# Cross-attention and expert layer on eight cores: decay rows written on chip, and the generators' joins inside the first expert tile

## What was changed

The rows that the DMA put in place are written by the engines. Gate values are laid out on 128 partitions (both halves of the chunk, each value twice), a tile's exponents are two accumulating matmuls of 128x512 (mask, then rows), and products with 0/1 patterns make `el` and `er` block-diagonal: GpSimd copies the patterns and writes the gate rows, VectorE writes `er` from the running maxima. The patterns come from the identity (`row_picks`). The masks are loaded once (64 rows, one tile) and `vbd` of tile 0 is loaded earlier. The running sums of batch 1, which were interleaved with the heads of tile 0, follow the residual. The joins, the transpose and the first squaring go into tile 0 behind `hidden(0, 1)`, and the later squarings move back by one to two places. The variance's root for tiles 1 to 3 goes from GpSimd to ScalarE.

```diff
-            def decay_rows(i):
-
-                sp.wait_ge(s_fixed[i], 16 * 2)
-                sp.wait_ge(s_av, i + 1)
-                sp.dma_start(el[i][GATE_ROW:GATE_ROW + NH], av[i][:, :]).then_inc(s_rows[i], 16)
-                sp.wait_ge(s_least, i + 1)
-                for b in range(2):
-                    sp.dma_start(er[i][MAX_ROW + b:MAX_ROW + b + 1], least[i][:, S * b:S * b + S]
-                                 ).then_inc(s_rows[i], 16)
...
+            sp.dma_start(elm[0:S, :], el_in[0:S, 0]).then_inc(s_mask, 16)
+            sp.dma_start(erm[0:S], er_in[0:S, :, 0:C]).then_inc(s_mask, 16)
             sp.dma_start(gmat[:, :, :, :], gens).then_inc(s_gens, 16)
+            load_tiles(vbd, ctx_v, 0, s_v)
             load_tiles(cT, ctx_t, 1, s_c)
-            sp.dma_start(el[0][:, :, :], el_in[:, 0:NB[0]]).then_inc(s_fixed[0], 16)
-            sp.dma_start(er[0][:, :, :, :], er_in[:, :, 0:NB[0]]).then_inc(s_fixed[0], 16)
-            load_tiles(vbd, ctx_v, 0, s_v)
             sp.dma_start(w1f[:, :, :], w1).then_inc(s_w1, 16)
             sp.dma_start(prm[:, :], params).then_inc(s_params, 16)
-            decay_rows(0)
             load_tiles(vbd, ctx_v, 1, s_v)
             sp.dma_start(w2s[:, :, :], w2).then_inc(s_w2, 16)
-            decay_rows(1)
...
+                pool.wait_ge(s_picks, i + 1)
+                link(g.tensor_copy(er[i][0:HALF].rearrange("r h k s -> r (h k) s"), delta[i][0:HALF]
+                                   .rearrange("r h k -> r (h k)").unsqueeze(2).broadcast_to([HALF, NH * C, S])))
+                g.tensor_copy(el[HALF:P, t0:t1].rearrange("r t b s -> r (t b) s"),
+                              beta[i][HALF:P].rearrange("r t b -> r (t b)").unsqueeze(2).broadcast_to([HALF, NB[i], S])
+                              ).then_inc(s_fixed, 1)
+                pool.wait_ge(s_fixed, i + 1)
+
+            def gate_rows_of(t):
+
+                i = batch_of(t)
+                pool.wait_ge(s_av, i + 1)
+                g.tensor_tensor(el[0:HALF, t], av[i][0:HALF].unsqueeze(1).broadcast_to([HALF, 2, S]),
+                                beta[i][0:HALF, t - BATCHES[i][0]].unsqueeze(2).broadcast_to([HALF, 2, S]), ALU.mult
+                                ).then_inc(s_el, 1)
...
+            query_rstd_first()
+            fixed_rows(0)
+            gate_rows_of(0)
+            fixed_rows(1)
+            pool.wait_ge(s_least, 1)
             for i in (1, 0):
                 series_start(i)
+            g.memset(xbd[:, TILES // 2:TILES], 0.0).then_inc(s_zeros, 1)
             g.memset(wT[:, :], 0.0)
...
             for i in range(W1_PARTS):
                 weights_low(i)
+                if i == 1:
+                    for t in range(1, TILES):
+                        gate_rows_of(t)
...
+            query_rstd_later()
             exp_power(0)
             exp_transposed(0)
+            decay(0)
...
-            log_sigmoid(1)
             head_squares(0)
+            softplus_start(1)
+            softplus_end(1)
             head_rstd(0)
+            query_heads(1)
             weights_high(2)
+            norm_rstd(0)
+            least_normalizer(1)
             weights_high(3)
-            least_normalizer(1)
-            norm_rstd(0)
-            decay(1)
             act.wait_ge(s_params, 16)
             norm_t(0)
+            decay(1)
             decay(2)
             decay(3)
...
+            def row_picks():
+
+                n = link.mark(v.tensor_tensor(fold[:, :], ident[:, 0:S], ident[:, S:P], ALU.add))
+                link.need(n)
+                for i in range(len(NB)):
+                    r = NH * NB[i]
+                    v.tensor_tensor(headrow[i][:, :], fold[:, 0:r], fold[:, r:2 * r], ALU.add)
+                    n = link.mark(v.reduce_sum(pairs[i][:, :], fold[:, 0:2 * r].rearrange("p (x k) -> p x k", k=C), AX_X))
+                    link.need(n)
+                    v.reduce_sum(delta[i][:, :, :], headrow[i][:, :].rearrange("p (h t k) -> p h k t", h=NH, k=C), AX_X)
+                    v.reduce_sum(beta[i][:, :, :], pairs[i][:, :].rearrange("p (b h t) -> p t b h", b=2, h=NH), AX_X
+                                 ).then_inc(s_picks, 1)
...
+                for b in range(2):
+                    for j in range(2):
+                        rows, cols = slice(S * b, S * b + S), slice(NH * last * b, NH * last * (b + 1))
+                        ins = v.tensor_tensor(
+                            gtok[i][rows, j, :, cols].rearrange("p d (h n) -> p d n h", h=NH),
+                            bank[rows].rearrange("p (n q) -> p n q", n=last)[:, :, NH * j:NH * j + NH].unsqueeze(1)
+                            .broadcast_to([S, 2, last, NH]),
+                            bgate[rows, NH * j:NH * j + NH].unsqueeze(1).unsqueeze(1).broadcast_to([S, 2, last, NH]),
+                            ALU.add)
+                ins.then_inc(s_gtok, 1)
...
             def decay_rows(i):

-                v.tensor_scalar(least[i][:, :], mx[i][:, :], -1.0, None, ALU.mult).then_inc(s_least, 1)
+                dve.wait_ge(s_picks, i + 1)
+                v.scalar_tensor_tensor(
+                    out=er[i][HALF:P].rearrange("r h k s -> r (h k) s"),
+                    in0=mx[i][HALF:P].unsqueeze(1).broadcast_to([HALF, NH * C, S]), scalar=-1.0,
+                    in1=delta[i][HALF:P].rearrange("r h k -> r (h k)").unsqueeze(2).broadcast_to([HALF, NH * C, S]),
+                    op0=ALU.mult, op1=ALU.mult).then_inc(s_least, 1)
                 yield
                 v.tensor_tensor(mld[i][:, :], cum[i][:, :], mx[i][:, :], ALU.add).then_inc(s_mld, 1)
...
+            row_picks()
+            gate_bias(0)
             query_stats(1)
-            gate_bias(0)
-            query_norm(1)
             together(chain(running(0), decay_rows(0)))
-            query_norm(2)
-            query_norm(3)
-            for k in range(1, GROUP):
-                series_term(2, k)
-            for i in (1, 0):
-                for k in range(2, GROUP):
-                    series_term(i, k)
+            for t in range(1, TILES):
+                query_norm(t)
             decayed(0)
+            series_term(2, 1)
+            series_term(2, 2)
+            together(heads(0))
             gate_bias(1)
-            together(first_tile(), second_batch())
+            head_variance(0)
+            series_term(2, 3)
+            head_scale(0)
+            residual(0)
+            together(chain(running(1), decay_rows(1)))
             norm_stats(0)
-            exp_join(0)
+            series_term(1, 2)
+            norm_apply(0)
+            series_term(1, 3)
             half_gate_bias()
-            norm_apply(0)
-            series_transposed()
+            norm_low(0)
             decayed(1)
-            norm_low(0)
             together(first_expert(0))
-            exp_square(0)
+            exp_join(1)
             together(second_expert(0), heads(1))
             head_variance(1)
             for t in range(TILES):
                 u, w = t + 1, t + 2
                 if t == 0:
-                    exp_square(1)
+                    for k in range(2, GROUP):
+                        series_term(0, k)
+                    exp_join(0)
...
+                    rotation_first()
                 together(expert(t, 0))
                 if t == 1:
+                    rotation_product()
+                together(expert(t, 1))
+                if t == 0:
+                    series_transposed()
+                if t == 1:
                     rotation_gate()
-                together(expert(t, 1))
-                if t == 0:
-                    exp_square(2)
                 if u < TILES:
                     norm_stats(u)
+                if t == 0:
+                    exp_square(0)
...
             def gates_t(i):
                 pe.wait_ge(s_gtok, i + 1)
-                for j in range(2):
-                    ins = m.transpose(gate_rows(i, j), gtok[i][:, j].rearrange("p h n -> p (h n)"), ident[:, :])
+                pe.wait_ge(s_picks, 1)
+                for j in range(1, -1, -1):
+                    ins = m.matmul(gate_rows(i, j), gtok[i][:, j].rearrange("p d r -> p (d r)"), fold[:, :],
+                                   start=True, stop=True)
...
             def exponents(t):
                 i = batch_of(t)
                 bank = exponent_bank(t)
-                pe.wait_ge(s_rows[i], 16 * 3)
+                pe.wait_ge(s_mask, 16 * 2)
+                pe.wait_ge(s_mask_zeros, 1)
                 if t > 0:
                     pe.wait_ge(s_xqT, TILES)
                     pe.wait_ge(s_enm, 2)
                 after(pe, s_d, t - 1)
-                for k in range(C):
-                    n = C * (t - BATCHES[i][0]) + k
-                    ins = m.matmul(bank[:, 256 * k:256 * k + 256], el[i][:, n, :], er[i][:, :, n, :],
-                                   start=True, stop=True)
-                ins.then_inc(s_e, 1)
```

(198 more changed lines are left out.)

26 lines of the change are left out of this document (9 added, 17 removed).

## The computation

```python
x = x + mlstm(_layernorm(x), ctx, ctx, ...)      # x, ctx: (128, 64, 128), 4 heads
x = x + ffn(_layernorm(x), ...)

# mlstm
igate = concat([q, k, v]) @ ig_kernel + ig_bias
fgate = concat([q, k, v]) @ fg_kernel + fg_bias
cums = cumsum(log_sigmoid(fgate))
log_D = where(tril, cums_s - cums_t + igate_t, -inf)
max_log_D = max(log_D, over t)
D = exp(log_D - max_log_D)
C = (q_h @ k_h.T / sqrt(DH)) * D
normalizer = maximum(abs(C.sum(-1)), exp(-max_log_D))
h = (C / (normalizer + 1e-6)) @ v_h               # then normalised per head

# ffn
w_dense = softmax over the top 2 of xn @ moe_gate_w + moe_gate_b
moe = sum over 8 experts of w_dense * (gelu(xn @ ew1 + eb1) @ ew2 + eb2)
for i in range(3):
    moe = moe @ expm(gens[i])
gate = sigmoid(concat([gelu(xn @ abel_w + abel_b), moe]) @ gc_w + gc_b)
out = residual + abel * (1 - gate) + moe * gate
```

## Baseline

| | |
|---|---|
| median of 3 runs | 117.84 us (117.75 to 117.94) |
| the profiled execution | 118.0 us, span 116.1 us on the slowest core |
| spans of the eight cores | 114.0 to 116.1 us |
| busy share of the span | PE 89%, VectorE 65%, ScalarE 50%, GpSimd 41% |
| chain that ended last, by engine | PE 65%, VectorE 13%, DMA 9%, GpSimd 3% |
| transfers | 6.58 MB, done for the most part by 26 us |

### Its profile

How to read it: one execution, slowest core, us unless ns; L and a number is a source line. 1 busy time by engine, 2 the same in 40 slices (tenths; PEclk the granted TensorE clock), 3 DMA queues, 4 the chain that set the end, 5 groups by cost and what they waited for, 6 DMA issues and landing times.

```text
span 116.1 us, 2498 instructions; the slowest of 8 cores (114.0 to 116.1 us)
## 1 busy us (share of the span) xinstructions
PE 103.8 (89%) x825; PEld 95.5 (82%) x825; DVE 75.1 (65%) x288; ACT 58.4 (50%) x147; POOL 48.1 (41%) x87
## 2 busy tenths in 40 slices
PE   6859995199998999999999999999999999999850
PEld 6749594189596999799999969999899999999740
DVE  5655996014998697577368977368987657524562
ACT  4073347033353888854975623636644846636220
POOL 7538970008057305749401959500767802330000
PEclk9985599755599999999999999999999999999996
DMA  2999999940000000000000000000010000100011
GB/s 75 167 303 225 261 228 234 358 175 3 0 9 0 0 6 3 0 0 8 0 0 0 8 0 0 0 0 0 6 45 0 0 6 6 45 0 0 6 45 45
DMA packets 2887, 6.58 MB, mean 57 GB/s; under 512 B 432, under 2 KB 1710, under 8 KB 2618
## 3 DMA queue, kind: packets, MB, share of 16 engines
q1 hardware_dynamic: 2682, 5.77, 18.2%
q0 software_dynamic: 192, 0.65, 2.2%
HBM read 5.86 MB, written 0.52 MB: 55 GB/s over the span
## 4 chain that ended last, share of the span: by engine, by line
PE 65%; DVE 13%; DMA 9%; issue 4%; POOL 3%; ACT 1%; SPq 1%; DVEq 0%; POOLq 0%
PE pb L1330 23%; DMA er<-least 7%; PE pb L1320 7%; PE pb L1321 6%; PE pb L1322 6%; PE pa L1193 4%; PE pa L1235 2%; DMA xs<-in_x 2%; PE pa L1179 2%; POOL rstd L422 2%; PE pa L1167 2%; PE pa L1352 2%; PE pa L1300 2%; PE pb L1167 1%; PE pa L1350 1%
## 5 line engine op out<-in xcount | busy, mean ns | idle before, releaser
L635 ACT ACTIVATE hT<-pb,prm 128x256 f32<-128x256 f32 x64 | 26.8, 469 | 16.1 <-PE pb L1322 15.9
L1330 PE MATMUL pb<-w2s,hT 128*128 128x128 f32 x256 | 33.8, 275 | 0.0
L1330 PEld LDWEIGHTS pb<-w2s,hT 128*128 128x128 f32 x256 | 31.1, 192 | 0.2 <-ACT hT L635 0.2
L986 DVE SCALAR_TENSOR_TENSOR acc<-pb,wr,acc 128x128 f32<-128x128 f32 x56 | 17.2, 343 | 15.7 <-PE pb L1330 15.6
L1320 PE MATMUL pb<-xnh,w1l 128*128 128x256 f32 x64 | 20.7, 324 | 0.0
L1322 PE MATMUL pb<-xnh,w1h 128*128 128x256 f32 x64 | 18.1, 282 | 0.0
L1321 PE MATMUL pb<-xnl,w1h 128*128 128x256 f32 x64 | 18.0, 282 | 0.0
L1320 PEld LDWEIGHTS pb<-xnh,w1l 128*128 128x128 f32 x64 | 12.2, 190 | 1.1 <-issue 0.8
L1321 PEld LDWEIGHTS pb<-xnl,w1h 128*128 128x128 f32 x64 | 12.1, 190 | 0.0
L1322 PEld LDWEIGHTS pb<-xnh,w1h 128*128 128x128 f32 x64 | 12.1, 188 | 0.0
L477 POOL TENSOR_TENSOR w1l<-w1f,w1h 128x512 fp32r<-128x512 f32 x4 | 5.4, 1379 | 14.0 <-ACT w1h L595 14.0
(11 more groups left out here) (187 smaller groups left out, 211.0 us busy)
## 6 DMA issues: line engine op xcount, KB each, us to landing
w1f<-in_w SPq DMA_DIRECT2D x1, 1024.0 KB, 15.2
w2s<-in_w SPq DMA_DIRECT2D x1, 1024.0 KB, 11.2
vbd<-in_ctx_v SPq DMA_DIRECT2D x1, 792.0 KB, 9.2
out<-res SPq DMA_DIRECT2D x4, 128.0 KB, 1.8
er<-in_er_in POOLq DMA_DIRECT2D x1, 420.0 KB, 15.7
xs<-in_x SPq DMA_DIRECT2D x1, 384.0 KB, 5.0
gmat<-in_gens SPq DMA_DIRECT2D x1, 384.0 KB, 6.2
cT<-in_ctx_t SPq DMA_DIRECT2D x1, 384.0 KB, 7.3
```

The lines of the kernel that those rows point to most:

```text
L635: a.activation(hT[:, e % 2, f, :], pb[:, f, 0:T], ACT.Gelu, bias=b1[:, HF * e + f:HF * e + f + 1]).then_inc(s_h, 1)
L986: ins = v.scalar_tensor_tensor(out=acc[:, par, c, :], in0=product, scalar=weight, in1=acc[:, par, c, :], op0=ALU.mult, op1=ALU.add)
L1330: ins = m.matmul(pb[:, 2 + e % 2, D * c:D * c + D], hT[:, e % 2, f, P * c:P * c + P], w2s[:, HF * e + f, :], start=(f == 0), stop=(f == HF ...
```

## Expected

Bound by tile 0's chain waiting for the maxima transfer, then TensorE alone from the second expert. A gain of 1 to 2.5 us against 2.34 us more TensorE work gave about 0 to 1.4 us slower: 118.3 us, range 115.6 to 120.4.

## Timing with the edit

Slower: a run takes 13.2% more time than it did.

The changed kernel takes 133.5 us, the median of 4 runs (132.66 to 133.74), against 117.84 us: a ratio of 1.1319, 95% interval 1.129 to 1.1348, or 15.7 us slower. Where some runs of an experiment had cores of one die at a lower clock than the others, the undisturbed runs and cores are given. Times inside an execution are those of its slowest core where no other is named.

A forecast was written before the change was run, and what follows sets the result against it.

The forecast's parts named there:

- the price of the generators' work inside tile 0: Behind the second expert's start in tile 0: two joins, first squaring and transpose add 2.34 us of TensorE, all on the chain.
- the time up to the second expert of tile 0: Start of `hidden(0, 1)`, 42.61 us before: expected at 40 to 41.5 us, a gain of 1 to 2.5 us.
- add to that side: VectorE's joins and series terms in tile 0 were said to add to the slower side; no size given.
- The transfer's 8.38 us: Wait for tile 0's maxima, queued among the weights: its removal brings the values 5 to 6 us earlier, to about 21 us.
- The running sums of batch 1, put at about 2 us: Between residual and second expert: sums hidden before now run one after another, giving back about 2 us of the gain.
- the exponents of tile 3 and the load of the gelu table: Before the second expert: these exponents come behind `hidden(0, 0)`, so the 1.28 us table load starts later against it.
- The clock was named as a risk: Before the experts: TensorE idles, clock was a mean of 0.75 from 23 to 41 us; exponents may again run slowly.

## Afterwards

### Why the prediction was wrong

The prediction said 118.3 us, range 115.6 to 120.4, with slower the likelier side; measured 133.5 us. The direction was right, the size was off by a factor of about thirty (0.5 us against 15.7 us). Two steps were too low: the price of the generators' work inside tile 0 by 7.6 us, and the time up to the second expert of tile 0 by 5 to 7 us.

- **Main cause: the generators' joins in the first expert tile.** They were priced at TensorE's own time, two joins and one squaring at 0.67 us and a transpose at 0.33 us, 2.34 us together. The stretch from the second expert of tile 0 to the first of tile 1 in fact grew by 9.9 us, from 18.5 to 28.4 us. This step of the prediction failed: it let VectorE only "add to that side" and gave that no time. VectorE worked off its queue in order. The first join stood in it ahead of the choice of the token's second expert and of the heads of tile 1, and VectorE stood still for 6.85 us until the join's products came; the next operation of that choice had its operands at 41.5 us and ran at 48.79 us. The second join came late in turn, TensorE stood idle for 2.84 us, and its clock was then granted at 0.55 for 7.2 us. With only the generators' work moved (joins, transpose, squarings and two series terms) and the rows still placed by DMA, the kernel took 127.94 us beside 118.13 us, 9.8 us more. With the changed kernel's VectorE order mended alone (the first join behind those heads, two series terms earlier), the stretch shrank by 6.0 us and the kernel took 129.17 us. Of the 9.9 us, then, 6.0 us are that order with the clock that it cost, and 2.34 us are the products as priced. Of the other 1.6 us, 1.1 us are two waits of TensorE, 0.8 us for the copy of a transposed square and 0.3 us for a gelu; the rest is not assigned. These are the figures of the slowest core. On six of the eight cores the clock came back sooner, the stretch grew by 8.6 us, and the order was 4.6 us of it.

- **The transfer's 8.38 us: right up to the values.** The values of tile 0 were forecast for about 21 us and came at 20.50 us, 6 us earlier, with the transposes, third powers and gates now behind the exponents as foreseen.

- **From the values to the second expert: wrong in size.** The second expert was forecast for 40 to 41.5 us, a gain of 1 to 2.5 us; it came at 46.61 us, 4.1 us later than before. In the trace two terms were too small. The running sums of batch 1, put at about 2 us, held VectorE for 4.1 us between the residual's end and the norm's statistics (29.2 to 33.3 us), 2.65 us of it one write that takes 0.73 us for tile 0. And a tile's exponents, now a mask product and a row product of full width each, take 1.73 us at the full clock where two tiles took 1.73 us before; the exponents of tile 3 and the load of the gelu table then stand ahead of the first gelu. From the norm's transpose to the second expert it is 11.15 us against 5.17 us before: 3.5 us more of exponents, 3.2 us of new waits, and 0.7 us less for a squaring that moved away.

- **What mends this stretch is not settled.** With the generators' work put back in front of the second expert, so that only the rows on chip were left, the kernel took 125.89 us beside 118.13 us, and all of the 7.8 us lay ahead of the second expert (50.80 us). The two changes taken singly cost 7.8 and 9.8 us, more than the 15.7 us of both together. The wait for the transfer (14.4 to 22.8 us) had hidden 4.1 us of VectorE's series terms, and without the wait they have to stand somewhere. But single cures did not bring the second expert earlier on the slowest core (46.83, 47.74 and 48.42 us against 46.61 us). With GpSimd kept off the write of the maxima it fell to 0.69 us and a later operation stretched instead (131.78 us). Without the mask products of tiles 1 to 3 the grant was 0.70 where it had been 1.00 (132.66 and 132.77 us). With the sums of batch 1 taken early a new wait of 4.5 us arose on ScalarE from the order that the edit chose (133.52 us). That the doubled exponents and the serial sums are the cause there is read from the traces, not shown by a run.

- **The clock was named as a risk, and its cost came in another place.** Low clock was expected ahead of the experts. There it was 0.57 from 23 to 31 us in the changed kernel, but 1.00 from there to the second expert, so the exponents did not run slowly. It fell inside the first expert tile, behind the idle stretch, where the prediction had no idle stretch.

### What to carry to other kernels

Moving work into a stretch that one engine bounds can cost more than that engine's time: follow every in-order queue that the moved work enters, and ask what stands behind each operation that has to wait for its operands. A long wait may be free storage for other work; before a transfer is taken off the path, list what runs in its shadow and find that work a new place. And an order that makes TensorE idle can cost twice: here 2.84 us of waiting, and then a lower clock over the next 7.2 us.

### What the runs showed of the hardware that was not expected

The same VectorE operation, 64x512 with two inputs in on-chip memory, took 0.69 us with GpSimd idle and 2.65 us beside GpSimd's reading operations, on all eight cores of either run. It began 0.27 us after the first of four such operations and ended 0.55 us after the last. The Trainium skill, page "SBUF — State Buffer", section "Who interferes with whom", says that a VectorE instruction with two inputs there contends with a GpSimd instruction that reads there, and that the loser blocks fully; the 2.65 us against 0.69 us agree. With GpSimd held back the block moved to a later VectorE operation: a scaling of two columns took 1.51 us instead of 0.17 us, while the two norm statistics ahead of it, beside the same GpSimd work, kept their 0.48 and 0.25 us. In the changed kernel a scaling of eight columns in the heads of tile 0 was hit as well: it took 1.28 and 1.26 us beside GpSimd's work on the two slowest cores, and 0.17 to 0.37 us on the other six.

TensorE's grant differed between cores that ran the same program, and the traces give its price. With VectorE's order mended, the stretch from the norm's transpose to the second expert took 11.15 us on the six cores that were granted 1.00 and 13.7 us on the two that were granted 0.75. After 2.84 us without a product the grant over the next 7.2 us was 0.55 on two cores of the changed kernel and 0.76 on six. With the mask products of three tiles left out it was 0.69 to 0.83 where it had been 1.00, so that on most cores less work took no less time.
